# Half-width masks with a buffer per level, own bodies for the first and last two steps, and a later own router, in a gated-delta attention and mixture-of-experts kernel

## The chip, the cores and the metric

The kernel runs on the 8 cores of one Trainium2 chip. Each core computes one of the eight sequences of the batch (256 tokens of 256 features) and no core waits for another. The metric is the device time in microseconds of the slowest core. A core has TensorE (PE, matmuls; its weight loads are PEld), VectorE (DVE), ScalarE (ACT), GpSimd (POOL) and SyncE (SP, which here only issues transfers). Each engine runs its own queue in order, and the queues meet only at semaphores.

## The reference

```python
xn = layernorm(x)                                  # x: 8 x 256 x 256
# attention branch: 16 key heads, 32 value heads, head size 128
q, k, v = silu(causal_conv4(xn @ W_qkv)); z = xn @ W_z
beta = sigmoid(xn @ W_b); decay = exp(-exp(A_log) * softplus(xn @ W_a + dt_bias))
for t in range(256):                               # per value head
    state = state * decay[t]
    delta = (v[t] - k[t] @ state) * beta[t]
    state = state + outer(k[t], delta)
    o[t] = q[t] @ state                            # q, k normalized
y = o * silu(z); y = y * rsqrt(mean(y * y) + 1e-6) * norm_w
s = y @ W_out.T
# mixture of experts: 8 experts, top 2
probs = softmax(gelu(xn @ rw1) @ rw2); wgt, idx = top_k(probs, 2)
for e in range(8):
    Ye = gelu(xn @ w1[e] + b1[e]) @ w2[e] + b2[e]
    Ce = gelu(b1[e]) @ w2[e] + b2[e]
    out += active(e, k) * wgt[k] * where(idx[k] == e, Ye, Ce)   # k = 0, 1
return x + s * silu(out)
```

`active(e, k)` is whether any token of the whole batch of eight sequences chose expert e as its k-th. So each core also routes the tokens of the seven other sequences, and only counts them.

## The kernel before

The work is a software pipeline of 18 steps (`drive`, `STEPS = NJ + LAG`). Step s starts key head s (its two value heads go together), inverts the matrix of head s-1, and solves and projects head s-2; `at_lag(n, stage)` runs a stage for the head that is n behind. Beside this, odd step 2e+3 runs the second layer of expert e (`product`), even step 2e+2 its bias-only part (`bias_only`), every step from 1 to 16 four column blocks of a first layer (`hidden`), and even steps 2 to 14 the layer norm, transpose and router of another sequence (the `pair_` stages). Each engine has one body for even steps and one for odd steps, which is nothing but a list of stages in the order in which the engine runs them. These lists are written by hand, and they are the only thing that sets the order; no scheduler moves anything.

What happens to one head, with the names that the rows show:

- Lag 0: `project_z`, `project_qk`, `project_v` (PE into `z_out_ps`, `qk_ps`, `v_ps`); `newest` on ACT and six `conv` taps on DVE; `silu`; `squares` and `square_sums`; `qk_hi` on ACT and `qk_lo` on POOL; `decays` on DVE (a scan over `decay_rows`, which a transfer brings); `E_strict` on POOL; `similarities` and `cross_similarities` on PE.
- Lag 1: `matrix_MA` (four DVE instructions into `M_A`) needs the similarities and E_strict. In this text a step begins where these four begin. `A_hi` on ACT releases `level_start`, then come seven levels. At level k DVE multiplies `inv_B` by a 0/-1 mask into `neg_P` (`mask`), PE updates `inv_B` and then `inv_BT_XT` with it (`level`), and ACT copies `inv_BT_XT` to `BT_XT` (`grow`). `unfold` and the last `grow` write `XT_final`.
- Lag 2: `solve`, `D_hi`, `residual`, `correct`, `D_lo`, `cross`, `right_side`, and the same again for the second chunk; `outputs`; `gated` (DVE, `yT`); `y_square` (ACT); `y_square_sums` (PE); `y_mean` (DVE, `y_mean_sq_eps`); `rms` (POOL, two powers into `y_rms`); `out` (PE) and `add` (DVE), once per value head.

The mask is nonzero in one half of the columns: at level k, in those whose bit k is 0. Before, it is nevertheless 128 columns wide for each of four units (64 at the last level), and there is a single buffer for it:

```python
n = x.j * NLEV + k
ready(dve, s_B, n)
for w in range(2):
    before(dve, s_Z[w], n)      # PE has read neg_P of the level before
wd = width(k)                   # 128, at the last level 64
v.tensor_tensor(nP[:, :, 0:wd], b_B[:, :, 0:wd], ...)
```

Ahead of the steps, ACT runs `early_head(0)`, `xT_hi(0)`, the copy of the decay and beta rows, `router_hidden(0)` and `decays_a`; PE runs the own router (`router(0)`, `logits(0)`) before the first projection.

## Time and profile before

| | us |
|---|---|
| median of 2 runs | 454.42 (449.3 to 459.55) |
| the profiled execution | 454.71 |
| its span on the slowest core, core 6 | 452.6 |
| spans of the eight cores | 445.5 to 452.6 |
| PE busy on core 6 | 385.0 (85%) |
| DVE busy | 361.5 (80%) |
| ACT busy | 351.3 (78%) |
| POOL busy | 322.0 (71%) |

The profile is of one execution, on its slowest core. The first `matrix_MA` begins at 37.9 us and the last, the sixteenth, at 413.1, so that 15 steps of about 25 us lie between, with a start of 38 us ahead of them and an end of 40 us behind. Busy shares are means over all of it; inside a step the engines are closer to full than the table shows. PE's busy time is modelled and holds some waiting.

### The profile page before, as it was taken

The numbers are of one execution on the slowest core, as the hardware profiler recorded it, in microseconds if no ns is written. First come the engines' busy times: TensorE is split into PE (matmuls) and PEld (weight loads), VectorE is DVE, ScalarE is ACT, GpSimd is POOL, SyncE is SP. The second block draws the span as 40 slices with busy tenths as digits, with TensorE's granted clock in tenths as the row PEclk, the third lists the DMA queues.
The fourth block names the chain that finished last, engine by engine and source line by source line (L and its number), as shares of the span: only waits on it lengthen the run. The fifth ranks groups of instructions, "written<-read, shape, count | busy, mean of one in ns | idle before, by whom it ended". The sixth has DMA issues, their size and how long they took to land. (4 is left out here: it accounts for less than half of the span.)

```text
span 452.6 us, 11895 instructions; the slowest of 8 cores (445.5 to 452.6 us)
## 1 busy us (share of the span) xinstructions
PE 385.0 (85%) x4122; PEld 328.7 (73%) x4122; DVE 361.5 (80%) x859; ACT 351.3 (78%) x752; POOL 322.0 (71%) x313
## 2 busy tenths in 40 slices
PE   0736788999889988799889988999889988997985
PEld 0524667898779877598778976898779877795773
DVE  3378889888998796587997789888998799998534
ACT  2787799687978887668896879687978889787722
...
GB/s 170 236 41 257 226 93 166 283 118 48 142 202 238 50 76 227 158 124 49 122 299 164 48 42 301 178 67 49 193 227 164 49 190 34 2 2 1 1 2 23
DMA packets 19035, 57.30 MB, mean 127 GB/s; under 512 B 2264, under 2 KB 6816, under 8 KB 16928
## 3 DMA queue, kind: packets, MB, share of 16 engines
...
## 5 line engine op out<-in xcount | busy, mean ns | idle before, releaser
L1157 DVE TENSOR_TENSOR neg_P<-inv_B,level_masks 128x512 f16<-128x512 f32 (+1 forms) x112 | 72.3, 646 | 20.9 <-PE inv_B L1522 11.3
L510 POOL TENSOR_TENSOR expert_lo<-expert_raw,expert_hi 128x512 f16<-128x512 f32 x64 | 74.7, 1188 | 1.0 <-ACT expert_hi L651 1.0
L770 ACT CAST BT_XT<-inv_BT_XT 128x384 f16<-128x384 f32 x160 | 69.5, 494 | 7.1 <-PE inv_BT_XT L1548 6.6
L572 POOL TENSOR_TENSOR y_rms<-y_mean_sq_eps,minus_half 128x2 f32<-128x2 f32 x32 | 36.5, 1154 | 50.8 <-DVE y_mean_sq_eps L1186 50.8
L497 POOL TENSOR_TENSOR w_lo<-w_raw,w_hi 128x512 f16<-128x512 f32 x48 | 54.7, 1162 | 15.0 <-ACT w_hi L644 14.8
L1087 DVE SCALAR_TENSOR_TENSOR conv<-qk_ps,conv_w,conv 128x255 f32<-128x255 f32 (+2 forms) x96 | 41.6, 474 | 1.2 <-ACT conv L716 0.8
L1087 DVE SCALAR_TENSOR_TENSOR conv<-v_ps,conv_w,conv 128x255 f32<-128x255 f32 (+2 forms) x96 | 41.6, 475 | 0.9
L1059 DVE TENSOR_TENSOR hidden_lo<-hidden,hidden_hi 128x256 f16<-128x256 f32 x64 | 38.1, 597 | 3.2 <-ACT hidden_hi L698 3.1
L1626 PE MATMUL z_out_ps<-w_out_scaled,yT 128*128 128x256 f32 x128 | 35.1, 398 | 5.9 <-DVE attn_sum L1199 5.5
L1539 PE MATMUL inv_B<-neg_P,BT_XT 128*128 128x128 f16 (+1 forms) x320 | 31.2, 217 | 9.1 <-DVE neg_P L1157 6.7
L1424 PE MATMUL expert_ps<-expert_hi,hidden_hi 128*128 128x256 f16 x128 | 34.9, 273 | 0.0
L1424 PE MATMUL expert_ps<-expert_hi,hidden_lo 128*128 128x256 f16 x128 | 34.9, 273 | 0.0
L1424 PE MATMUL expert_ps<-expert_lo,hidden_hi 128*128 128x256 f16 x128 | 34.9, 273 | 0.0
L695 ACT ACTIVATE hidden<-expert_ps,b 128x256 f32<-128x256 f32 x64 | 30.5, 477 | 4.1 <-PE expert_ps L1406 2.9
L1548 PE MATMUL inv_BT_XT<-BT_XT,neg_P 128*128 128x192 f16 x256 | 32.3, 250 | 0.0
L1539 PEld LDWEIGHTS inv_B<-neg_P,BT_XT 128*128 128x128 f16 x320 | 21.1, 99 | 15.3 <-DVE neg_P L1157 13.0
L1199 DVE SCALAR_TENSOR_TENSOR attn_sum<-z_out_ps,y_rms,attn_sum 128x256 f32<-128x256 f32 x62 | 26.8, 472 | 6.0 <-PE z_out_ps L1626 6.0
L552 POOL TENSOR_TENSOR M_lo<-M_A,M_hi 128x512 f16<-128x512 f32 x16 | 18.5, 1155 | 18.2 <-ACT M_hi L759 18.2
L1406 PE MATMUL expert_ps<-xT_hi,expert_hi 128*128 128x256 f16 x128 | 24.5, 273 | 7.1 <-ACT hidden L695 5.5
L698 ACT CAST hidden_hi<-hidden 128x256 f16<-128x256 f32 x64 | 25.9, 405 | 5.1
L1626 PEld LDWEIGHTS z_out_ps<-w_out_scaled,yT 128*128 128x128 f32 x128 | 22.4, 195 | 9.5 <-issue 7.4
L1130 DVE SCALAR_TENSOR_TENSOR M_A<-qk_ps,beta_scaled,E_incl_strict 128x256 f32<-128x256 f32 x64 | 26.4, 473 | 2.2 <-POOL E_incl_strict L532 1.4
...
## 6 DMA issues: line engine op xcount, KB each, us to landing
...
decay_rows<-decay_scratch SPq DMA_DIRECT2D x16, 256.0 KB, 12.9
w_out_raw<-in_wattn SPq DMA_DIRECT2D x16, 256.0 KB, 6.3
...
x_other<-in_x SPq DMA_DIRECT2D x7, 256.0 KB, 16.8
```

The costliest lines, as they stand in the source:

```text
L497: g.tensor_tensor(wl[:, h % HRING, cols], wraw[:, h % HRAW, cols], wh[:, h % HRING, cols], ALU.subtract).then_inc(s_wlo, 1)
L510: g.tensor_tensor(el[:, u % ERING, cols], eraw[:, u % ERAW, cols], eh[:, u % ERING, cols], ALU.subtract).then_inc(s_elo, 1)
L572: g.tensor_tensor(yr[x.p][:, :, w], yme[:, :, w], mhalf[:, 0:2], ALU.pow).then_inc(s_yr, 1)
L695: a.activation(g32[:, n % 2], hid_ps, ACT.Gelu, bias=b1[:, n:n + 1]).then_inc(s_g32, 1)
L770: a.copy(XX[(k + 1) % 2][:, 2 * w:2 * w + 2], b_X[:, 2 * w:2 * w + 2, 0:P + HALF]).then_inc(s_X, 1)
L1059: v.tensor_tensor(gl[:, n % IC], g32[:, n % 2], gh[:, n % IC], ALU.subtract).then_inc(s_gl, 1)
L1087: ins = v.scalar_tensor_tensor(cv[:, m, old:], raw_ps[half][:, m % 2 * T:(m % 2 + 1) * T - old], cw[:, n:n + 1], cv[:, m, old:], ALU.mult, ...
L1157: v.tensor_tensor(nP[:, :, 0:wd], b_B[:, :, 0:wd], nmask[:, k:k + 1, 0:wd].to_broadcast([P, 4, wd]), ALU.mult).then_inc(s_nP, 1)
L1424: last = mm(eout[:, t, :], x[:, k, t * P:(t + 1) * P], w[:, slot, k * H:(k + 1) * H], start=(k == 0 and m == 0 and t == 0), stop=(k == IC ...
L1539: last = mm(b_B[:, u, 0:wd], left, nP[:, u, 0:wd], start=False, stop=(k == NLEV - 2), skip_group_check=True)
L1548: last = mm(b_X[:, u, 0:P + HALF], nP[:, u, :], old[:, u], start=False, stop=False, skip_group_check=True)
L1626: last = mm(rows(b_z)[:, ch, :], yT[x.p][:, w, ch * P:(ch + 1) * P], wos[:, x.p, w * H:(w + 1) * H], start=True, stop=True)
```

## The change

1. `mask` reads and writes only the columns whose bit k is 0 (`lower_cols`; 256 elements a partition instead of 512 at levels 0 to 5, as runs of 2^k), into a buffer of its own per level. The buffers are zeroed once by POOL. It waits for `inv_BT_XT` updates of the same level one head back, no longer for those of the level before.
2. `level` updates `inv_B` in those columns only: 64 columns per matmul instead of 128 at levels 0 to 4, 32 instead of 64 at level 5, with stepped operands. The update of `inv_BT_XT` uses the whole buffer as weights, as before.
3. The first two steps and the last two have bodies of their own on ACT, DVE, POOL and PE. Those of the even and odd steps between are in another order.
4. The own router runs in step 0, behind the decays on ACT and behind `project_qk` on PE; ACT transposes x (`xT_hi(0)`) before it rounds the first head's weights.
5. `x_other` has one buffer instead of two, so its load waits for the transposes of the pair before; `R1` lies in `level_masks`, and the decay and beta rows lie in `y_squares` (the rows after the change show these names).

```diff
-        xo = ring("x_other", 2, [P, NT, H])
+        xo = sb("x_other", [P, NT, H])
-        nP = sb("neg_P", [P, 4, P], F16)
+        nP = ring("neg_P", NLEV - 1, [P, 4, P], F16) + [sb("neg_P_last", [P, 4, HALF], F16)]
...
+        def lower_cols(a, k):
+            return a.rearrange("p u (b two t) -> p u b two t", two=2, t=2 ** k)[:, :, :, 0, :]
...
             def load_pair(s):
                 p = pair_of(s + 1)
                 if p is not None:
-                    before(sp, s_tr, p - 1)
+                    before(sp, s_tr, p)
...
+            for k in range(NLEV):
+                g.memset(nP[k][:], 0.0).then_inc(s_zero, 1)
...
             def mask(x, k):
                 for w in range(2):
-                    before(dve, s_Z[w], n)
-                wd = width(k)
-                v.tensor_tensor(nP[:, :, 0:wd], b_B[:, :, 0:wd], nmask[:, k:k + 1, 0:wd].to_broadcast([P, 4, wd]),
+                    spare(dve, s_Z[w], n, NLEV)
+                blocks = P // 2 ** (k + 1)
+                v.tensor_tensor(lower_cols(nP[k][:], k) if k < NLEV - 1 else nP[k][:].unsqueeze(2), lower_cols(b_B[:], k),
...
             def level(x, k):
-                    wd = width(k + 1)
+                    blocks = P // 2 ** (k + 1) if k < NLEV - 2 else 1
-                            last = mm(b_B[:, u, 0:wd], left, nP[:, u, 0:wd], start=False, stop=(k == NLEV - 2), skip_group_check=True)
+                            last = mm(lower_cols(b_B[:, u:u + 1, :], k)[:, 0, 0:blocks], left, lower_cols(nP[k][:, u:u + 1, :], k)[:, 0, 0:blocks],
+                                      start=False, stop=(k == NLEV - 2), skip_group_check=True)
```

The new order of the PE's odd step, whole, since the prediction speaks of it (`at_lag` written as a prefix number):

```text
0 project_z, 2 solve 0, product 0, 1 level_start, 2 residual 0, 0 project_qk, 2 correct 0, 1 level 0,
product 1, 2 cross, 1 level 1, 0 project_v, 2 solve 1, 1 level 2, product 2, 2 residual 1, product 3,
1 level 3, 2 correct 1, 0 v_to_tokens, hidden 0, 2 outputs, 0 square_sums, 1 level 4, hidden 1,
2 y_square_sums, hidden 2, 2 out 0, 1 level 5, hidden 3, 2 out 1, 1 level 6, 0 similarities,
0 cross_similarities
```

In the same notation, the beginning of DVE's second step and PE's next-to-last step, whole:

```text
DVE, step 1:  route part 0, 1 matrix_MA, route part 1, route part 2, 1 mask 0, 1 end_decay, 1 mask 1, ...
PE, step 16:  2 solve 0, bias_only, 2 residual 0, hidden 0, 2 correct 0, 1 level_start, 2 cross, hidden 1,
              2 solve 1, 2 residual 1, 1 level 0, 2 correct 1, 2 outputs, 1 level 1, 1 level 2, hidden 2,
              1 level 3, 2 y_square_sums, 1 level 4, 2 out 0, 1 level 5, hidden 3, 2 out 1, 1 level 6, counts
```

In step 17 PE's list is that of the odd step before, without the stages that have nothing to do. In step 1, DVE before ran route part 2 only behind mask 4. In an odd step of PE before, `square_sums` stands behind level 3, `outputs` behind `v_to_tokens`, and `similarities` behind `hidden 1`; `level 6` is last in both step kinds.

ACT in the start, from its first rounding on (the `y_squares` rows of now are the `a_b_rows` and `exp_rows` of before), before:

```order
L644 CAST w_hi<-w_raw 128x512 x3
L637 CAST xT_hi<-qk_ps 128x2x2x128
L828 COPY a_b_rows<-v_ps 64x256
L656 ACT_TABLE_LOAD
L656 ACTIVATE router_hidden<-expert_ps 128x256
L670 ACTIVATE exp_rows<-a_b_rows 32x256
L671 ACT_TABLE_LOAD
L671 ACTIVATE exp_a<-small_inputs 32x1
L673 ACTIVATE exp_rows<-exp_rows 32x256
L674 ACTIVATE exp_rows<-a_b_rows 32x256
L685 ACT_TABLE_LOAD
L685 ACTIVATE gelu_b<-b 128x64
```

and now:

```order
L687 CAST xT_hi<-qk_ps 128x2x2x128
L694 CAST w_hi<-w_raw 128x512 x3
L878 COPY y_squares<-v_ps 64x256
L720 ACTIVATE y_squares<-y_squares 32x256
L721 ACTIVATE exp_a<-small_inputs 32x1
L723 ACTIVATE y_squares<-y_squares 32x256
L724 ACTIVATE y_squares<-y_squares 32x256
L728 ACT_TABLE_LOAD
L728 ACTIVATE decay_rows_cut<-y_squares 32x256
L730 ACT_TABLE_LOAD
L730 ACTIVATE decay_rows_cut<-decay_rows_cut,neg_exp_a 32x256
L706 ACT_TABLE_LOAD
```

`xT_hi` moved ahead of the first `w_hi` rounding, and the router's hidden layer and the gelu of b1, with their table load, moved from ahead of `decay_rows_cut` to behind it.

POOL, from an even step's powers of `rms` to the end of that step, before:

```order
L572 TENSOR_TENSOR y_rms<-y_mean_sq_eps,minus_half 128x2 x2
L552 TENSOR_TENSOR M_lo<-M_A,M_hi 128x512
L532 TENSOR_TENSOR E_incl_strict<-E_incl_strict,small_inputs 128x512
L510 TENSOR_TENSOR expert_lo<-expert_raw,expert_hi 128x512 x2
L527 TENSOR_TENSOR k_norm<-qk_square_sums,plus_half 128x2
```

and now:

```order
L578 TENSOR_TENSOR y_rms<-y_mean_sq_eps,minus_half 128x2 x2
L533 TENSOR_TENSOR k_norm<-qk_square_sums,plus_half 128x2
L516 TENSOR_TENSOR expert_lo<-expert_raw,expert_hi 128x512
L558 TENSOR_TENSOR M_lo<-M_A,M_hi 128x512
L538 TENSOR_TENSOR E_incl_strict<-E_incl_strict,small_inputs 128x512
```

`E_strict`, for which the next step's `matrix_MA` waits, moved from third to last.

DVE, in an odd step, from the addition of the expert's output to `y_mean`, before:

```order
L1071 SCALAR_TENSOR_TENSOR ffn_sum<-expert_ps,gate,ffn_sum 128x256 x2
L1157 TENSOR_TENSOR neg_P<-inv_B,level_masks 128x512
L1094 TENSOR_SCALAR qk_square_sums<-qk_ps 128x4
L1180 TENSOR_TENSOR yT<-z_out_ps,silu_zT 128x512
L1059 TENSOR_TENSOR hidden_lo<-hidden,hidden_hi 128x256
L1099 RECIPROCAL k_inverse_square_sum<-qk_square_sums 128x2
L1101 TENSOR_SCALAR q_eps<-qk_square_sums 128x2
L1157 TENSOR_TENSOR neg_P<-inv_B,level_masks 128x512
L1059 TENSOR_TENSOR hidden_lo<-hidden,hidden_hi 128x256
L1186 SCALAR_TENSOR_TENSOR y_mean_sq_eps<-z_out_ps,q_eps 128x4
L1119 SCALAR_TENSOR_TENSOR E_incl_strict<-decay_rows,level_masks 128x512
```

and now:

```order
L1190 SCALAR_TENSOR_TENSOR ffn_sum<-expert_ps,gate,ffn_sum 128x256 x2
L1238 SCALAR_TENSOR_TENSOR E_incl_strict<-decay_rows,level_masks 128x512
L1278 TENSOR_TENSOR neg_P<-inv_B,level_masks 128x16x16
L1301 TENSOR_TENSOR yT<-z_out_ps,silu_zT 128x512
L1178 TENSOR_TENSOR hidden_lo<-hidden,hidden_hi 128x256
L1278 TENSOR_TENSOR neg_P<-inv_B,level_masks 128x8x32
L1213 TENSOR_SCALAR qk_square_sums<-qk_ps 128x4
L1307 SCALAR_TENSOR_TENSOR y_mean_sq_eps<-z_out_ps,q_eps 128x4
```

The scan of the decays (the row that writes `E_incl_strict`) moved from behind `y_mean` to ahead of the gate `yT`, and the masks write 256 elements a partition.

## Rows read from the trace of the kernel before

**Rows 1.** Spans and granted TensorE clock by core
```profile
core 6: 452.6 us, clock 0.968
core 7: 448.1 us, clock 0.964
```

**Rows 2.** Stretches: us, busy (instructions) of PE, PEld, DVE, ACT, POOL; clock; DMA
```profile
186.50:215.00 28.50, 24.72 (x257) 22.09 (x257) 19.51 (x45) 19.86 (x43) 19.07 (x20) 0.94 0.53 114
...
265.00:289.40 24.40, 21.62 (x234) 18.09 (x231) 22.82 (x55) 20.97 (x46) 20.43 (x20) 1.00 0.68 197
289.40:314.00 24.60, 23.82 (x282) 21.55 (x281) 19.67 (x46) 20.12 (x44) 19.81 (x20) 1.00 0.39 98
...
413.00:431.00 18.00, 14.65 (x175) 11.87 (x173) 11.95 (x31) 13.31 (x33) 7.34 (x7) 1.00 0.01 2
```

**Rows 3.** DVE groups: line, shapes, count; busy, mean ns; idle before
```profile
L1157 DVE TENSOR_TENSOR neg_P<-inv_B,level_masks 128x512 f16<-128x512 f32 x96 | 65.7, 684 | 20.4 <-PE inv_B L1522 11.3 <-PE inv_BT_XT L1546 5.2 <-PE inv_BT_XT L1548 3.4
...
L1157 DVE TENSOR_TENSOR neg_P<-inv_B,level_masks 128x256 f16<-128x256 f32 x16 | 6.6, 414 | 0.5 <-PE inv_BT_XT L1550 0.5
```

**Rows 4.** PE timeline in an odd step: start us, us, instruction
```profile
295.95 0.39 PE L1539 MATMUL inv_B<-neg_P,BT_XT 128*128 128x128 f16 x4
296.17 0.49 PE L1548 MATMUL inv_BT_XT<-BT_XT,neg_P 128*128 128x192 f16 x4
...
310.60 0.28 PE L1539 MATMUL inv_B<-neg_P,BT_XT 128*128 128x64 f16 x4
310.71 0.28 PE L1550 MATMUL inv_BT_XT<-BT_XT,neg_P 128*128 128x64 f16 x4
```

**Rows 5.** PE and ACT timelines in the start
```profile
7.88 1.08 PE L1338 MATMUL qk_ps<-small_inputs,x_normed 128*128 128x128 f32 x4 [7.88 <-DVE x_normed L936]
...
9.88 1.66 ACT L644 CAST w_hi<-w_raw 128x512 f16<-128x512 f32 x3 [7.87 <-DMA w_raw<-in_wattn]
11.45 0.57 ACT L637 CAST xT_hi<-qk_ps 128x512 f16<-128x512 f32 x1
...
14.39 0.37 ACT L828 COPY a_b_rows<-v_ps 64x256 f32<-64x256 f32 x1 [2.37 <-PE v_ps L1344]
...
16.07 0.39 ACT L656 ACTIVATE router_hidden<-expert_ps 128x256 f32<-128x256 f32 x1
...
26.23 0.83 ACT L716 ACTIVATE conv<-qk_ps,conv_w 128x256 f32<-128x256 f32 x2
```

**Rows 6.** DVE timeline: where steps 1 and 2 begin
```profile
37.90 1.66 DVE L1130 SCALAR_TENSOR_TENSOR M_A<-qk_ps,beta_scaled,E_incl_strict 128x256 f32<-128x256 f32 x4 [1.39 <-POOL E_incl_strict L532]
...
61.13 1.65 DVE L1130 SCALAR_TENSOR_TENSOR M_A<-qk_ps,beta_scaled,E_incl_strict 128x256 f32<-128x256 f32 x4
```

**Rows 7.** POOL group of the memsets at the start
```profile
L581 POOL MEMSET XT_final<- 128x512 f16 x2 | 1.0, 523 | 0.0
```

**Rows 8.** DVE and POOL timeline at the end of an even step
```profile
282.18 0.16 DVE L1186 SCALAR_TENSOR_TENSOR y_mean_sq_eps<-z_out_ps,q_eps 128x4 f32<-128x4 f32 x1
...
282.42 2.48 POOL L572 TENSOR_TENSOR y_rms<-y_mean_sq_eps,minus_half 128x2 f32<-128x2 f32 x2 [0.85 <-DVE y_mean_sq_eps L1186]
284.87 1.15 POOL L552 TENSOR_TENSOR M_lo<-M_A,M_hi 128x512 f16<-128x512 f32 x1
285.99 1.45 POOL L532 TENSOR_TENSOR E_incl_strict<-E_incl_strict,small_inputs 128x512 f32<-128x512 f32 x1
```

**Rows 9.** SP, PE and DVE timelines: a load of x_other and its neighbours
```profile
268.27 0.88 SPq L429 DMA_DIRECT2D x_other<-in_x  x1
269.19 0.71 SPq L433 DMA_DIRECT2D decay_rows<-decay_scratch  x1
...
285.03 0.66 PE L1338 MATMUL expert_ps<-small_inputs,x_other 128*128 128x128 f32 x4 [0.33 <-ACT hidden L695]
...
308.78 1.23 DVE L1119 TENSOR_TENSOR_SCAN E_incl_strict<-decay_rows,level_masks 128x512 f32<-128x512 f32 x1
```

**Rows 10.** DMA issues of the page: KB each, median us to landing
```profile
decay_rows<-decay_scratch SPq DMA_DIRECT2D x16, 256.0 KB, 12.9
```

495 lines of the change are left out of this document (371 added, 124 removed).

## The prediction

> **What bounds the kernel now.** I read the spans of the cores first, then the busy time of every engine in stretches of one step, then the groups of instructions, and only then the timelines of one even and one odd step. The core spans say what a change can be measured against: the profiled core needed 452.6 us where its neighbour of the same die needed 448.1 [rows 1], and the reason stands in the stretches: the one from 186.5 to 215 ran at a granted clock of 0.94 of 2.4 GHz on the mean, so partly at 1.2, and took 28.5 us for a step that elsewhere takes 24.6 [rows 2]. So some 4.5 us of this profile are a stretch at half clock, which needs no change to go away.
>
> In the stretches every engine is close to full, and a different one in each kind of step. The even step (265.0 to 289.4) has DVE at 22.82 of 24.4 us with PE at 21.62; the odd one (289.4 to 314.0) has PE at 23.82 of 24.6 us and DVE at 19.67 [rows 2]. So even steps are set by DVE with what it waits for, and odd ones by PE. A saving on DVE is worth something in even steps only, one on PE mainly in odd steps. The last two steps are another thing: 18.0 and 21.6 us (the rest of the span from 431) in which nobody is above 81% busy in the first, so there a chain of latencies counts.
>
> **The masks.** A mask of 512 elements takes 684 ns, one of 256 (today's last level) 414 ns, so six of seven masks per head get 0.27 us shorter [rows 3]: 1.62 us of DVE per step, 25.9 us over 16 heads. The 20.4 us that DVE stood idle ahead of its 96 long masks (0.21 us each) were partly waits for the `inv_BT_XT` matmuls, which the buffers per level remove (the 5.2 and 3.4 us in that row). No row shows a mask with stepped operands; the bounds are 414 ns (as if dense) and 684 ns (as if nothing were halved), and I take 414, since the existing short mask, which already skips half of each unit, is the nearest row.
>
> **The matmuls of the levels.** Four `inv_B` matmuls of 128 columns hold PE for 0.22 us (295.95 to 296.17), four of 64 columns for 0.11 us (310.60 to 310.71) [rows 4]. Levels 0 to 4 thus save 0.11 us each and level 5, from 64 to 32 columns, at most half of that: 0.6 us of PE per step. Here too no row shows a stepped destination; the bounds are 0.6 and 0. The rows are all of contiguous columns; I take 0.6. The Trainium skill ("Advanced Engine Details and Errata", section PSUM Cachelines) says that non-contiguous access to PSUM significantly slows down matmuls, and that every two consecutive elements should be contiguous. That speaks against this edit, above all at level 0, where single columns alternate. By it level 0 would save nothing, which in the seven odd steps would add 7 x 0.11 = 0.8 us to the sum below.
>
> **Even steps.** If DVE alone counted, 1.62 us would go. But the next step's `matrix_MA` also waits for `E_strict`, and this is now the last of five stages behind `rms` on POOL. From `y_mean` (282.18) to the powers is 0.24 us, the powers take 2.48, `M_lo` 1.15, `E_strict` 1.45 [rows 8]; the other two are one power (at most half of 2.48) and one difference of 128x512 as `M_lo` is, 1.15. That is 7.7 us at most from `y_mean` to `matrix_MA`; I take 7.3, as consecutive instructions start a little before the one ahead has ended (284.87 plus 1.15 is later than 285.99). Today `y_mean` comes 17.2 us into the step. In its new place it has six short masks ahead instead of five long ones (2.48 against 3.42 us) and the decay scan (1.23 us [rows 9]) as well, 0.3 us more; five masks that no longer wait 0.21 us each give back 1.0, and PE, whose `outputs` must come first, four times 0.11. So `y_mean` at about 16.1 us and the step at 23.4: 1.0 us saved, with bounds of 0 and 1.6.
>
> **Odd steps.** PE saves the 0.6 us, and it stood unbusy for 0.8 us of 24.6 [rows 2]. In its new list `outputs` no longer stands behind `square_sums`, so the chain from `outputs` by `y_mean`, the powers, `add`, `out` to the last level starts earlier, and those gaps should close. DVE's 1.62 us are hidden there, since it has 4.9 us of slack; if PE ever waited for DVE they would be worth something. I take 1.4 us, with bounds of 0.6 and 2.2.
>
> Steps 2 to 15 are seven pairs: 7 x (1.0 + 1.4) = 16.8 us, bounds 4.2 and 26.6.
>
> **The start.** `xT_hi` stands at 11.45 behind the rounding of the first weights, which waited for its transfer until 9.88; PE's transposes, its input, ended at 8.96, so it moves up by some 2.3 us. The router's hidden layer ends 1.7 us behind the copy of the decay rows (16.46 against 14.76) and leaves the path [rows 5]. The gelu of b1 and some table loads go from there too. I have no rows for them here; they lie in the 9.8 us between the router's end and the first `conv` at 26.23 [rows 5], and I bound their part by a quarter of that, 2.5 us. That is 4 to 6.5 us for the decays. Step 1 begins at 37.90, having waited for `E_strict` [rows 6]; ahead of that POOL now has all four expert differences instead of two (2.3 us more), whose rounding on ACT also precedes the silus, and PE has the router between its projections. I take 5 us, bounds 2 and 6.5. The seven memsets (six of 0.52 us and a half one, 3.4 us [rows 7]) run behind the first `w_lo` on POOL, which then waits for the second `w_hi` rounding, an ACT instruction that today follows the row at 26.23; even 5 us earlier that leaves them covered. Uncovered they would cost 3.4 us.
>
> **Step 1 and the end.** Step 1 takes 23.2 us (37.90 to 61.13 [rows 6]). Its masks save 1.6 us, but two parts of the own routing now stand ahead of the first mask: 1.5 us, bounds 0 and 3. In step 17 PE's list is the same stage by stage, so its 21.6 us stay. In step 16 the levels are a chain, where six shorter masks would show, but level 6 now waits behind both `out` stages, and so behind `rms`: 0.5 us saved, bounds -1 and 2.
>
> **The sum.** 454.7 (the profiled time, 2.1 over its span and within 0.3 of the median of the runs) less 5, 1.5, 16.8 and 0.5, that is 23.8, gives 430.9 us, and I say 431. All upper bounds together (38.1 us, and the 4.5 us of half clock gone) would be 412, all lower ones (5.2 us) 449.5.
>
> **Rival 1, stepped operands cost as much as whole ones.** Then the levels' columns save nothing on PE and the masks nothing on DVE, and only the order and the waits are left. Even steps gain 0, odd steps 0.8: 5.6 + 7 = 12.6 us saved, 442 us. For it: no row shows such a pattern. Against it: today's short mask already skips 64 of every 128 columns, and its 256 elements less are 1.05 ns each.
>
> **Rival 2, POOL's tail sets both halves.** If `y_mean` in even steps comes no earlier than today's 17.2 us, `matrix_MA` follows at 24.5 and the even step gains nothing, with the odd one at its lower bound of 0.6. Then 4.2 + 7 = 11.2 us are saved, 443.5 us. For it speaks that the scan and one more mask moved ahead of `y_mean`; against it that the queues run ahead of each other, so that an odd step can take back what an even one lost.
>
> **Rival 3, slower: the single `x_other` buffer.** Its load is first in an odd step's list on SP and is issued today at 268.27, in the even step before, with the decay rows right behind it (269.19). Now it waits for that step's transposes at 285.03, and the decay rows, w_out and weights are queued behind it on SP: 16.8 us later [rows 9]. The scan on DVE was at 19.4 us of the odd step (308.78) and now stands ahead of `yT`, with what is ahead of it run without a wait about 11 us in, at some 300. From 286.6 that leaves 13.4 us for the landing, where the median over the run is 12.9 [rows 10]. Each microsecond above 13.4 is a wait of DVE in six odd steps, and behind it `E_strict`, `yT` and all else. From 17.4 us of landing on, the 24 us are used up and it gets slower; at 21 us it would be 6 x 7.6 = 46 us lost against 24 won, 477 us. Against it: the six loads would come in a calmer moment than today's, since the weights are no longer ahead of them.
>
> **A fourth case, more than I take:** both kinds of step near their upper bounds, 418 us.
>
> **How the numbers follow.** The forecast with its neighbourhood (424 to 437) gets 0.50, the fourth case 0.16, rival 1 0.12, rival 2 0.13, small gains between 445 and the old time 0.06, rival 3 0.03. A measurement can tell about 2% from no change, so faster means below 445.3 and slower above 463.5. Rivals 1 and 2 are faster too by this bound, but close to it, and I count a fifth of them as no change: faster 0.85, within 2% 0.12, slower 0.03. The range runs from 417, which takes in the fourth case, to 446, which takes in both rivals.
>
> **What would show it.** Masks of 414 ns at every level, or longer ones at levels 0 to 2, decide rival 1 on DVE; the distance from four `inv_B` matmuls to the next instruction (0.11 or 0.22 us), level by level, decides it on PE. The first `M_A` at about 33 us shows the start. An even step of 23.4 and an odd one of 23.2 us show the rest, with DVE waiting for `E_strict` at the end of even steps. A wait of DVE's scan for `decay_rows` would be rival 3. The forecast is wrong if the pair is not between 45.5 and 48 us, or if the half-clock stretches change in number.

## The result and the profile after

The changed kernel takes **467.9 us** (median of 11 runs, 463.7 to 470.7) against 451.9 for the kernel before (10 runs): a ratio of 1.035, interval 1.030 to 1.039. It is slower, where the prediction said 431 us. The profiled execution took 466.0 us and its page is that of core 2, with a span of 463.8. (Here and below the medians are of all executions of a kernel; the ratios leave out those in the slower of its two states, in which one die needs longer at a lower clock, or the time is over 1.5% above the fastest.)

The spans by core of the kernel after, against [rows 1]:

```profile
core 0: 449.9 us, clock 0.965
core 1: 458.6 us, clock 0.951
core 2: 463.8 us, clock 0.942
...
core 6: 463.6 us, clock 0.949
core 7: 450.6 us, clock 0.966
```

Before, seven of eight cores lay between 445.5 and 448.8 us and one at 452.6. After, three lie near 450 and five between 456 and 464. The time is that of the slowest core, so two questions have to be kept apart: why even the fastest core is no faster than before, and why others are slower still. The profiled execution flatters the changed kernel a little: over eleven executions its fastest core has a median of 453.4 us and its slowest 465.5, where the kernel before has 444.8 and 448.9 over 27 executions of a later comparison. The distance from the first `M_A` of one step to that of the next, in us, worked out from the timelines of each core, shows both:

```
                    first M_A  step 1   2     3     4     5    6    7    8     14   15   rest
before, core 7        37.6      23.7  24.6  24.8  24.7  24.7 24.4 24.7 24.4   25.1 24.9  41.6
after,  core 0        40.1      22.7  25.2  23.8  26.0  23.8 26.1 23.8 26.1   24.9 25.0  38.8
after,  core 2        36.5      28.3  29.6  23.8  26.0  23.8 26.0 24.0 31.1   24.9 25.1  39.7
```

(Steps 9 to 13, left out, repeat the pairs within 1.4 us.) Four things are to be seen: the start is later on core 0, an odd step is 0.9 us shorter, an even one, from step 4 to step 12, 1.4 to 1.7 us **longer**, and steps 1, 2 and 8 of core 2 are 4 to 6 us longer than those of core 0.

**The masks did what was forecast on VectorE.** The group of the kernel after on core 0, against [rows 3]:

```profile
L1278 DVE TENSOR_TENSOR neg_P<-inv_B,level_masks 128x256 f16<-128x256 f32 x96 | 40.1, 418 | 11.8 <-PE inv_B L1719 6.2 <-PE inv_B L1736 4.8
```

96 masks at 418 ns, where they took 684: 25.6 us of VectorE gone. The idle time ahead of them is 11.8 us on this core; the 20.4 us of [rows 3] are those of core 6, and on core 7, which had no long step, it was 15.9 before. Rival 1 is refuted on VectorE. On TensorE the products with columns two apart and further, against [rows 4]; the last of these groups is the one whose columns alternate singly:

```profile
L1736 PE MATMUL inv_B<-neg_P,BT_XT 128*128 128x64 f16 x256 | 20.5, 193 | 5.3 <-DVE neg_P L1278 2.2 <-ACT BT_XT L820 1.6
...
L1736 PE MATMUL inv_B<-neg_P,A_hi 128*128 128x64 f16 x64 | 6.2, 240 | 0.3 <-DVE neg_P L1278 0.3
```

The 256 matmuls of levels 1 to 4 held TensorE for 26.6 us before (the same groups of core 7) and 20.5 now. Those of level 0 took 6.5 us before and take 6.2: nothing, or nearly so. The Trainium skill ("Advanced Engine Details and Errata", section PSUM Cachelines) says that every two consecutive elements should be contiguous; by that rule level 0 saves nothing, and the trace agrees, 240 ns per matmul against 225 before. The same section of the Trainium skill says that any non-contiguous access slows matmuls down significantly, and there the measurement differs: with the columns in runs of two and more a matmul of 64 columns took 193 ns, as long as the contiguous ones of 64 columns took at level 5 before (193 ns).

**The end of an even step** is where the time is lost. VectorE and GpSimd of core 2 from 344 us; the columns are start, duration, engine, line, operation, names, shapes:

```profile
345.39 0.69 DVE L1062 TENSOR_TENSOR xoT_lo<-expert_ps,xoT_hi 128x512 f16<-128x512 f32 x1 [1.17 <-ACT xoT_hi L687]
346.00 1.52 DVE L1178 TENSOR_TENSOR hidden_lo<-hidden,hidden_hi 128x256 f16<-128x256 f32 x1
347.44 0.86 DVE L1320 SCALAR_TENSOR_TENSOR attn_sum<-z_out_ps,y_rms,attn_sum 128x256 f32<-128x256 f32 x2
348.23 1.87 DVE L1228 TENSOR_TENSOR beta_scaled<-gin_beta_cols,k_inverse_square_sum 128x4 f32<-128x4 f32 x1
...
350.29 1.66 DVE L1249 SCALAR_TENSOR_TENSOR M_A<-qk_ps,beta_scaled,E_incl_strict 128x256 f32<-128x256 f32 x4
...
344.86 1.16 POOL L558 TENSOR_TENSOR M_lo<-M_A,M_hi 128x512 f16<-128x512 f32 x1
345.98 1.26 POOL L538 TENSOR_TENSOR E_incl_strict<-E_incl_strict,small_inputs 128x512 f32<-128x512 f32 x1
347.18 0.60 POOL L481 DMA_DIRECT2D w_hi<-in_wattn  x1
347.80 2.27 POOL L503 TENSOR_TENSOR w_lo<-w_raw,w_hi 128x512 f16<-128x512 f32 x2
```

`beta_scaled` multiplies 4 elements per partition and took 1.87 us. It took 143 ns on the mean in the kernel before. It began while GpSimd was in its pair of `w_lo` and ended at 350.10, with that pair (350.07). `hidden_lo` above it, 0.41 us elsewhere, ends 0.28 us after `E_strict` does. Both have two inputs in SBUF; `attn_sum`, `xoT_lo` and the masks, with one of two inputs in PSUM, show no such thing. `E_strict`, on which rival 2 and the prediction rested, is done at 347.24, 3 us before `M_A`: it is not what `M_A` waits for.

**Step 1** shows the same on the five slow cores. VectorE and GpSimd of core 2, then VectorE of core 0:

```profile
41.32 5.15 DVE L1120 TENSOR_TENSOR own_second<-own_second,small_inputs 128x16 f32<-128x16 f32 x1
...
41.80 4.48 POOL L516 TENSOR_TENSOR expert_lo<-expert_raw,expert_hi 128x512 f16<-128x512 f32 x4
```
```profile
44.96 0.17 DVE L1120 TENSOR_TENSOR own_second<-own_second,small_inputs 128x16 f32<-128x16 f32 x1
```

The two groups of cores differ in when GpSimd's row begins. On the five slow cores it begins 0.48 us after the instruction (41.80 against 41.32) and the instruction ends with the row. On the three others GpSimd first waits 0.4 to 1.0 us for the transfer of `expert_raw`, so that its row begins 0.8 to 1.4 us after the instruction, which is then through.

**The start.** The prediction wanted the first `M_A` at 33 us; it comes at 36.5 to 40.9, and at 39.9 on core 7. SyncE's queue and VectorE of that core:

```profile
21.05 0.34 SPq L454 DMA_DIRECT2D decay_scratch<-decay_rows_cut  x1
...
29.35 0.34 SPq L439 DMA_DIRECT2D decay_rows<-decay_scratch  x1
...
34.75 1.22 DVE L1238 TENSOR_TENSOR_SCAN E_incl_strict<-decay_rows,level_masks 128x512 f32<-128x512 f32 x1 [6.77 <-DMA decay_rows<-decay_scratch]
```

The decay chain is 4.3 us earlier, as forecast (its store goes out at 21.05 against 25.31 in the kernel before). But the store of 32 KB then takes 7.2 us to land, where it took 1.5, and the load of the rows waits for it. On the same core GpSimd issued two transfers shortly before the store:

```profile
18.05 0.31 POOL L594 MEMSET neg_P_last<- 128x256 f16 x1
18.31 0.76 POOL L481 DMA_DIRECT2D w_hi<-in_wattn  x1
19.06 0.54 POOL L492 DMA_DIRECT2D expert_hi<-in_wffn  x1
```

These two transfers, 896 KB together, went out at 13.7 and 14.5 in the kernel before. Now seven memsets stand ahead of them. Whether the two transfers are what holds the store is tested below.

### The profile page after: what moved, and what is told of

Same layout as the page of the kernel before. It is cut to its first block and busy times, and to the rows that moved or that the text cites. A ratio compares the mean times of both kernels' runs of the same rounds, so it can differ in the third digit from the quotient of the medians.

```text
span 463.8 us, 11898 instructions; the slowest of 8 cores (449.9 to 463.8 us)
## 1 busy us (share of the span) xinstructions
PE 390.0 (84%) x4122; PEld 323.8 (70%) x4122; DVE 356.2 (77%) x859; ACT 350.0 (75%) x753; POOL 317.7 (68%) x320
## 3 DMA queue, kind: packets, MB, share of 16 engines
q1 hardware_dynamic: 14800, 43.16, 36.2%
## 5 line engine op out<-in xcount | busy, mean ns | idle before, releaser
L820 ACT CAST BT_XT<-inv_BT_XT 128x384 f16<-128x384 f32 x160 | 70.4, 506 | 13.7 <-PE inv_BT_XT L1746 7.3
L516 POOL TENSOR_TENSOR expert_lo<-expert_raw,expert_hi 128x512 f16<-128x512 f32 x64 | 77.8, 1238 | 0.0
L578 POOL TENSOR_TENSOR y_rms<-y_mean_sq_eps,minus_half 128x2 f32<-128x2 f32 x32 | 25.5, 811 | 41.0 <-DVE y_mean_sq_eps L1307 40.3
L1278 DVE TENSOR_TENSOR neg_P<-inv_B,level_masks 128x256 f16<-128x256 f32 x96 | 40.2, 419 | 14.9 <-PE inv_B L1736 7.6
L1178 DVE TENSOR_TENSOR hidden_lo<-hidden,hidden_hi 128x256 f16<-128x256 f32 x64 | 40.2, 630 | 5.5 <-ACT hidden_hi L748 5.2
L1824 PE MATMUL z_out_ps<-w_out_scaled,yT 128*128 128x256 f32 x128 | 36.4, 410 | 2.7 <-DVE attn_sum L1320 2.4
L745 ACT ACTIVATE hidden<-expert_ps,b 128x256 f32<-128x256 f32 x64 | 30.7, 479 | 9.6 <-PE expert_ps L1603 9.4
L538 POOL TENSOR_TENSOR E_incl_strict<-E_incl_strict,small_inputs 128x512 f32<-128x512 f32 x16 | 20.3, 1266 | 21.7 <-DVE E_incl_strict L1238 21.7
L804 ACT CAST A_hi<-M_A 128x512 f16<-128x512 f32 x16 | 9.9, 618 | 27.7 <-DVE M_A L1249 27.7
L1736 PE MATMUL inv_B<-neg_P,BT_XT 128*128 128x64 f16 (+1 forms) x320 | 25.4, 193 | 5.9 <-ACT BT_XT L820 1.6
L1603 PE MATMUL expert_ps<-xT_hi,expert_hi 128*128 128x256 f16 x128 | 25.5, 282 | 4.9 <-ACT hidden L745 4.1
L1824 PEld LDWEIGHTS z_out_ps<-w_out_scaled,yT 128*128 128x128 f32 x128 | 23.2, 201 | 7.6 <-issue 5.4
## 6 DMA issues: line engine op xcount, KB each, us to landing
expert_raw<-in_wffn SPq DMA_DIRECT2D x16, 1024.0 KB, 14.5
```

Of the source, the lines that this page charges most:

```text
L516: g.tensor_tensor(el[:, u % ERING, cols], eraw[:, u % ERAW, cols], eh[:, u % ERING, cols], ALU.subtract).then_inc(s_elo, 1)
L745: a.activation(g32[:, n % 2], hid_ps, ACT.Gelu, bias=b1[:, n:n + 1]).then_inc(s_g32, 1)
L820: a.copy(XX[(k + 1) % 2][:, 2 * w:2 * w + 2], b_X[:, 2 * w:2 * w + 2, 0:P + HALF]).then_inc(s_X, 1)
L1178: v.tensor_tensor(gl[:, n % IC], g32[:, n % 2], gh[:, n % IC], ALU.subtract).then_inc(s_gl, 1)
L1278: v.tensor_tensor(lower_cols(nP[k][:], k) if k < NLEV - 1 else nP[k][:].unsqueeze(2), lower_cols(b_B[:], k), lower_cols(nmask[:, k:k + 1, ...
L1603: last = mm(hid_ps, w[:, slot, kk * I + k * P:kk * I + (k + 1) * P], x[:, kk, :], start=(m == 0 and kk == 0), stop=(m == 2 and kk == KH - 1))
```

## The experiments

Each ratio is to the kernel before on the same chip. "Undisturbed" is the shortest span of the eight cores in the profiled execution (before: 445.5), "slowest" the longest. The expectations name theories by letters. L is that rows of GpSimd instructions hold small VectorE instructions, Q that GpSimd's transfers hold the store; what another letter stands for, each expectation says.

### beta_scaled one place earlier

```
 even step, VectorE
   at_lag(0, scales)
+  at_lag(0, beta_scaled)
   ...
   at_lag(2, add, 1)
-  at_lag(0, beta_scaled)
   pair_logits(s)
```

> The changed kernel with one line moved: in the even step VectorE forms beta_scaled right behind the scales, as the odd step does, and not behind the last add of the step. Theory L (a VectorE instruction whose two inputs both lie in SBUF does not run while GpSimd goes through a row of instructions without a pause; beta_scaled, 4 elements, took 1.87 us at 348.23 and ended with GpSimd's w_lo pair at 350.07): its time falls to 0.15 to 0.7 us, even steps go from 26.1 to about 24.4, seven of them give 11 to 12 us, and the time against the kernel before comes to about 456 us (ratio 1.01). Rival X (the end of the even step is held by another chain, xT_hi, xoT_lo, router_hidden and the projected pair, and the next M_A only seems to wait for beta_scaled): even steps shorten by less than 0.5 us, time 464 to 468. Rival S (beta_scaled waits for its own semaphores, the readers of the last step's values): it stays long in the new place, and what follows it is late too, time 468 to 475.

Measured: 463.2 us, ratio 1.023 (1.016 to 1.030); undisturbed 444.8, slowest 460.8. VectorE at the end of an even step on core 1:

```profile
275.74 0.17 DVE L1228 TENSOR_TENSOR beta_scaled<-gin_beta_cols,k_inverse_square_sum 128x4 f32<-128x4 f32 x1
...
282.72 0.87 DVE L1249 SCALAR_TENSOR_TENSOR M_A<-qk_ps,beta_scaled,E_incl_strict 128x256 f32<-128x256 f32 x2
```

Even steps from the fourth to the twelfth went from 26.1 to 24.2 us on every core and odd ones from 23.8 to 24.0: that is theory L, and rivals X and S are refuted. Over the steps from the third on it makes 5 x 1.9 less 6 x 0.2, some 8 us, and the fastest core did gain 8.2 (453.4 to 445.2, medians over the executions). It is not the 12 expected, as only five of the seven even steps had the long `beta_scaled` on every core. The time gained only 4.7 us, since the slowest core has other troubles (below).

### GpSimd's row moved instead

```
 odd step, GpSimd
   cast_head(s + 2)
+  at_lag(1, M_lo)
   head_lo(s + 1, 0)
   head_lo(s + 1, 1)
   cast_expert(s + 1)
-  at_lag(1, M_lo)
```

> The changed kernel with GpSimd's list of the odd step changed alone: M_lo stands ahead of the two w_lo parts and the expert weight's transfer, so that GpSimd has nothing to run between the end of an even step and M_hi of the next. VectorE's list is not touched, beta_scaled stays the last but one of the even step. Theory L: beta_scaled takes 0.15 us at its old place, hidden_lo ahead of it may stay at 1.5 us (GpSimd's E_strict is still beside it), even steps shorten by 1.6 to 1.9 us and the time comes to about 456 us, if the w_lo parts that now come some 5 us later in the odd step hold nobody. Rival S (its own semaphores) and rival X (another chain sets the end): beta_scaled still takes 1.87 us, or it is short and the step does not change; time 466 to 470.

Measured: 471.2 us, ratio 1.038 (1.029 to 1.048). VectorE's list is untouched, and on core 3:

```profile
288.60 1.53 DVE L1178 TENSOR_TENSOR hidden_lo<-hidden,hidden_hi 128x256 f16<-128x256 f32 x1
290.84 0.14 DVE L1228 TENSOR_TENSOR beta_scaled<-gin_beta_cols,k_inverse_square_sum 128x4 f32<-128x4 f32 x1
```

The same instruction at the same place takes 0.14 us when GpSimd has nothing to run, and `hidden_lo` stays at 1.53 beside `E_strict`. That is the cleanest evidence for L: no semaphore and no order on VectorE was changed. The even steps came to 24.3. As a kernel it is worse: GpSimd stands idle for `M_hi` for 5.9 us in most odd steps (4.8 before the edit), has the `w_lo` pair still to run after it, and odd steps take 25.7 to 27.9. The time missed the expected 456 us by 15: the estimate that the late `w_lo` would hold nobody was wrong.

### The routing moved, and the wait that passed on

```
 second step, VectorE
-  route_part(s, 2)
   at_lag(1, mask, 0)
   ...
   at_lag(1, mask, 4)
+  route_part(s, 2)
```

> The changed kernel with the third part of the own routing (route part 2, with own_second) moved back in the second step from ahead of mask 0 to behind mask 4. Theory L: own_second took 5.15 us on five cores because GpSimd ran four expert_lo without a pause beside it; at the new place GpSimd has single instructions and waits, no own_second takes over 1.4 us, the second step takes 22.3 to 22.8 us on all cores instead of 28.3 on five, and the step after loses the half-clock stretch that followed on some cores (29.6 to 30.7 against 25.1). The slowest core gains 5.6 to 10 us: 458 to 462 us. Rival C (the five cores run at half clock there and everything is long, own_second with it): the second step stays at 28 on some cores and the time at 466 to 470.

Measured: 466.6 us, ratio 1.030 (1.022 to 1.037), where 458 to 462 was expected. No `own_second` takes over 1.2 us now, but on core 2 the next VectorE instruction with two SBUF inputs is, and GpSimd's row beside it is 41.90 to 46.39:

```profile
42.49 4.08 DVE L1257 TENSOR_TENSOR end_decay_scaled<-E_incl_strict,beta_scaled 128x2 f32<-128x2 f32 x1
```

The second step took 25.3 to 29.1 us. So I moved that one too, behind mask 3 with `M_A_cross`:

> The changed kernel with VectorE's second step alone changed: the own routing's third part behind mask 4, and end_decay_scaled with M_A_cross behind mask 3, so that no VectorE instruction whose two inputs both lie in SBUF is reached while GpSimd goes through its row of four expert_lo. The run with the routing alone moved showed the wait passing on to the next such instruction: end_decay_scaled, 2 elements, took 4.08 us (42.49 to 46.57) and ended with GpSimd's row. Theory L (GpSimd's row holds such instructions): no VectorE instruction of the second step takes over 1.5 us, the step takes 22 to 23.5 us on all cores, and the slowest core gains 4 to 7 us: 460 to 463 us. Rival C (TensorE's low granted clock makes the second step long): steps of 27 to 28 us remain although nothing on VectorE is long, 466 to 468 us.

Measured: 466.5 us, ratio 1.033 (1.030 to 1.036). The step took 25.7 us on seven cores and 25.3 on one. The 28.3 are gone, and with them the steps of 27 to 28 us that rival C wanted, but it is not 22 to 23.5: theory L explains 2.6 of the 5 us. TensorE now waits 2.2 to 2.7 us for `M_A_cross` (its `v_ps` is free only then) and up to 2.8 us for a hidden part on ScalarE. The time didn't move, as step 2 took 29.2 to 30.7 us on five cores and 25.2 on three. So a shorter step 1 doesn't by itself make step 2 short.

### GpSimd's transfers behind its row

```
 first step, GpSimd
-  cast_head(s + 2)
-  cast_expert(s + 1)
   ...
   expert_lo(s, 3)
+  cast_head(s + 2)
+  cast_expert(s + 1)
```

> The changed kernel with GpSimd's two casting transfers of the first step (w_hi of head 2, 384 KB, and expert_hi of unit 1, 512 KB, issued at 18.3 and 19.1 behind the memsets) moved behind the four expert_lo, to about 30 us. Theory Q (the decay rows' store, issued at 21.05, lands only after 7.2 us since the transfers of GpSimd fill the DMA engines; before, GpSimd issued them at 13.7 and they were through): the store lands in 1.5 to 2 us, the decay rows' load lands near 28 instead of 34.8, VectorE's scan starts there, and the first M_A comes at 33 to 35 instead of 39.9. The second step may then wait for expert_hi, which lands near 40, so between 1 and 6 us of it reach the end: 462 to 467 us. Rival (the store is slow by itself, whatever runs beside it): landing stays at 7 us, first M_A at 39.9, time 467 to 470.

Measured: 467.3 us, ratio 1.033 (1.025 to 1.042). On core 2:

```profile
21.22 0.34 SPq L454 DMA_DIRECT2D decay_scratch<-decay_rows_cut  x1
...
23.11 0.34 SPq L439 DMA_DIRECT2D decay_rows<-decay_scratch  x1
```
```profile
28.57 1.72 DVE L1238 TENSOR_TENSOR_SCAN E_incl_strict<-decay_rows,level_masks 128x512 f32<-128x512 f32 x1 [0.42 <-DMA decay_rows<-decay_scratch]
...
32.56 2.35 DVE L1228 TENSOR_TENSOR beta_scaled<-gin_beta_cols,k_inverse_square_sum 128x4 f32<-128x4 f32 x1
```

Theory Q holds: the store lands in 1.5 us, the load now follows it by 1.9 us instead of 8.3, and the first `M_A` came at 35.4 to 36.3 us on all cores. Some 2.2 us of the gain went to another `beta_scaled` beside a row of GpSimd. The rest went in step 1, which took 28.4 to 30.5 us: on core 2 GpSimd waits 6.9 us in it for `expert_hi`, which now lands later. The time is just above the 462 to 467 expected.

### Repairs together

`expert_hi` ahead of the memsets, `w_hi` behind the row, and the edits above:

> The changed kernel with beta_scaled behind the scales in the even steps, the second step's VectorE order of the run above, and GpSimd's expert_hi of unit 1 issued ahead of the memsets (w_hi of head 2 behind the expert_lo row of the first step). By the theory of GpSimd's rows and of the store behind its transfers the gains add up: 11 to 12 us of the even steps, 5 to 6 of the second step, 3 to 5 of the start, so 467.9 less 20 to 23 gives 445 to 448 us, and down to 440 if the half-clock stretches behind the long second step go too. If the waits only pass on to later instructions: 455 to 460 us.

Measured: 461.7 us, ratio 1.023 (1.020 to 1.027); undisturbed 442.2, slowest 458.4. The expectation was missed by 14 us. The undisturbed core did gain 7.7 us, but step 1 took 25.2 to 31.4. Waits passed on again, and to an instruction of another kind: `q_eps`, which multiplies 2 elements of one SBUF tensor by a constant, took 3.25 us beside GpSimd. The first `M_A` came at 37.4 to 38.2. VectorE and the end of GpSimd's row on core 2:

```profile
34.05 3.25 DVE L1220 TENSOR_SCALAR q_eps<-qk_square_sums 128x2 f32<-128x2 f32 x1
...
36.11 1.16 POOL L503 TENSOR_TENSOR w_lo<-w_raw,w_hi 128x512 f16<-128x512 f32 x1
```

### The masks alone, and the orders alone

The kernel before with the buffers per level, the stepped operands, one `x_other` buffer and the shared scratch buffers that make room, in its own orders; and the changed kernel with whole masks and products.

> The kernel before with the half-width masks alone: a buffer per level, the stepped matmul operands, the memsets behind GpSimd's two transfers of the first step (where it had idled 12 us), one x_other buffer and the shared scratch buffers that make room; all orders are those of before. Theory M (the masks' 1.62 us of VectorE and TensorE's 0.6 us a step lie on the path, as the prediction had them): each step from the third on falls from 24.5 to 23.3 to 23.9 us, 435 to 445 us. Rival N (something else ends last in each step, ScalarE's copies between the levels or GpSimd, or the two-input instructions now meet GpSimd's rows): the steps stay within 0.2 us of 24.5, 448 to 453 us.

> The changed kernel with full-width masks and full-width products of them again, in its own orders. Where the masks' time lies on the path, odd steps go from 23.8 to about 25 us and even ones from 26.1 to about 27, and the time from 468 to 480 to 490 us. Where the ends of the steps are set by beta_scaled behind GpSimd's w_lo pair (its end follows GpSimd, not the masks), the even steps stay at 26.1 to 26.5, the odd ones grow by 0.5 to 1 us, 470 to 476 us.

Measured: the masks alone 455.0 us, ratio 1.007 (1.005 to 1.010); the orders alone 475.9 us, ratio 1.052 (1.047 to 1.057). One even and one odd step by stretches (us; busy time of PE, PEld, DVE, ACT, POOL; clock; DMA). In this order: before, core 7; masks alone, core 2; after, core 0; `beta_early`, core 1; orders alone, core 2:

```profile
258.31:282.73 24.42, 21.64 (x236) 18.11 (x234) 22.83 (x55) 20.95 (x46) 20.44 (x20) 1.00 0.73 197
...
sum 49.11, PE 45.56 PEld 39.76 DVE 42.59 ACT 41.06 POOL 40.31; mean PE 22.78 PEld 19.88 DVE 21.29 ACT 20.53 POOL 20.16
```
```profile
258.39:282.63 24.24, 21.48 (x236) 17.86 (x233) 20.98 (x55) 20.86 (x46) 20.55 (x20) 1.00 0.53 146
282.63:306.78 24.15, 23.57 (x286) 21.13 (x284) 18.35 (x47) 20.13 (x44) 19.59 (x20) 1.00 0.57 152
sum 48.39, PE 45.05 PEld 38.99 DVE 39.32 ACT 40.99 POOL 40.14; mean PE 22.53 PEld 19.50 DVE 19.66 ACT 20.50 POOL 20.07
```
```profile
sum 49.86, PE 45.88 PEld 38.54 DVE 41.16 ACT 40.75 POOL 39.59; mean PE 22.94 PEld 19.27 DVE 20.58 ACT 20.38 POOL 19.79
```
```profile
sum 48.36, PE 45.69 PEld 38.66 DVE 40.40 ACT 40.88 POOL 39.42; mean PE 22.84 PEld 19.33 DVE 20.20 ACT 20.44 POOL 19.71
```
```profile
sum 50.81, PE 46.75 PEld 39.26 DVE 43.83 ACT 40.97 POOL 39.59; mean PE 23.38 PEld 19.63 DVE 21.92 ACT 20.48 POOL 19.80
```

The masks take 3.3 us of VectorE out of a pair and the pair gets **0.72 us** shorter. TensorE is busy 45 to 47 of 48 to 51 us in all five, and only 0.5 us of that went with the masks. The even step, which I had called VectorE's, went from 24.42 to 24.24 with VectorE's busy time down from 22.83 to 20.98: nearly 2 us of VectorE's time bought 0.2. In the changed orders the masks are worth 0.95 us a pair (50.81 to 49.86) and 8.0 us of the whole. And the new orders, with `beta_scaled` repaired, give 48.36, the same as the old orders with the masks: they brought nothing in these steps.

The traces show a part of why. Ahead of the `inv_B` matmuls of levels 1 to 4 TensorE had stood idle 7.6 us for the mask and 1.2 us for `BT_XT`, ScalarE's copy between the levels (core 7, all heads). With the masks alone it stands 0.7 us for the mask and 4.0 us for `BT_XT` (core 2): the wait passed on to the next engine. No run shortened ScalarE's copies or TensorE's work, so what sets the regular steps stays open.

The masks alone were slower than before, and outside both ranges expected, for another reason. Their first `M_A` came at 40.1 to 40.7 us against 37.2 to 38.1. VectorE and GpSimd on core 1:

```profile
14.80 3.73 DVE L979 TENSOR_SCALAR y_squares<-y_squares,small_inputs 32x256 f32<-32x256 f32 x1 [2.04 <-ACT y_squares L832]
```
```profile
15.25 2.88 POOL L595 MEMSET neg_P<- 128x512 f16 x6
18.04 0.34 POOL L595 MEMSET neg_P_last<- 128x256 f16 x1
```

The instruction is the first of the decay chain and took 0.34 us before; it ends 0.15 us after the memsets. So I moved the memsets to the very start:

```
 GpSimd, start
   g.memset(mhalf[:], -0.5)
+  for k in range(NLEV):
+      g.memset(nP[k][:], 0.0)
   pool.wait_ge(s_cst, 2)
```

> The kernel before with the half-width masks alone, and the memsets of their buffers at the very start of GpSimd's list, where it waited 3.8 us for the first statistics, in place of 15.3 to 18.4 us. In the run of the masks alone a VectorE instruction of the decay chain with its operands in SBUF (32x256) took 3.73 us beside that row of memsets (0.34 in the kernel before) and the first M_A came at 40.5 us against 37.6. Theory L (GpSimd's row holds it, memsets too): the instruction is back at 0.34 us, the first M_A at 37.5 to 38, and the time 3 us below the run of the masks: 450 to 453 us, ratio 0.995 to 1.003. Rival (the shared scratch buffer of the a and b rows makes that instruction slow): first M_A stays at 40.5, 454 to 456 us.

Measured: **451.5 us, ratio 0.999 (0.998 to 1.001)**; undisturbed 439.4, slowest 446.6. The instruction takes 0.34 us again (14.28), the first `M_A` comes at 37.3 to 38.1, and the time is 3.5 us below the masks alone, as theory L had it. The fastest core gained 5.3 us on that of the kernel before (439.5 against 444.8, medians over all executions), about what 0.72 us in each of seven pairs gives; the slowest gained nothing (449.4 against 448.9).

> The run of the masks with early memsets, and ScalarE's two first tasks exchanged as in the changed kernel: xT_hi ahead of the three w_hi casts. The casts took 9.9 to 11.5 us and xT_hi stood behind them, though its transposes were done at 9.4. Expected: the decay chain and with it the first M_A 1 to 1.7 us earlier (36 to 36.8), where the decay rows' store then doesn't meet GpSimd's transfers, which end near 24; the steps stay at 24.2: 449 to 452 us, ratio 0.99 to 1.0. Rival: the store, issued at 23.7 in place of 25.3, waits for those transfers and the start gains under 0.5 us.

Measured: 450.6 us, ratio 0.998 (0.995 to 1.000). The first `M_A` came at 35.8 to 36.2 on four cores and 37.0 to 37.8 on the others. A gain of 0.2%, which its interval just fails to separate from none.

### The second step run by the odd body

> The changed kernel with its second step run by the body of the odd steps (of the changed kernel) on all five lists, in place of a body of its own. In its own body ScalarE goes between the functions of the expert's hidden layer and of the silus five times, where an odd step does so twice (table loads of 1.28 us at 40.94, 43.68, 53.70, 58.01 and 60.22 against two), and TensorE waits 2.6 us for a hidden part. With VectorE's long waits of that step taken out the step still took 25.7 us. Theory T (the table loads and the waits behind them make the second step long and let TensorE's clock fall): steps 1 and 2 take 22.5 to 24 and 24.5 to 26 us, few half-clock stretches between 50 and 100 us, 456 to 462 us. Rival R (VectorE's routing beside GpSimd's row is all of it): since the odd body also has route part 2 early, the step stays at 27 to 28.5 us, 465 to 469 us.

Measured: 467.6 us, ratio 1.035 (1.032 to 1.037). The second step took 27.9 to 35.6 us, and the time is rival R's. It tells less than I meant, as the odd body also puts the routing beside GpSimd's row: on core 5 a routing instruction of 16 elements was held for 7.19 us, until the last of seven GpSimd instructions in a row had ended. With the two other repairs:

> The changed kernel with three edits: beta_scaled behind the scales in the even steps, the second step run by the odd body, the memsets at the start of GpSimd's list (so that its two transfers are issued at 14.4 us and end near 24). Theories L, Q and T together: even steps 24.2, the second step 23 to 24, the first M_A at 36 to 38: 445 to 452 us, ratio 0.985 to 1.0. If the second step keeps its 28 us and its half-clock stretches: 457 to 460 us.

Measured: 454.5 us, ratio 1.008 (1.004 to 1.011), between the two ranges expected; undisturbed 440.0, slowest 449.9; even steps 24.2, first `M_A` at 34.0 to 37.2, step 1 still 25.8 to 31.3. VectorE and GpSimd on core 5:

```profile
42.64 1.24 DVE L1141 SCALAR_TENSOR_TENSOR own_probs<-own_first,own_probs 128x16 f32<-128x16 f32 x1
43.92 0.17 DVE L1118 TENSOR_REDUCE own_second_prob<-own_probs 128x2 f32<-128x16 f32 x1
44.12 1.14 DVE L1119 TENSOR_TENSOR own_second<-own_probs,own_second_prob 128x16 f32<-128x16 f32 x1
45.29 1.08 DVE L1120 TENSOR_TENSOR own_second<-own_second,small_inputs 128x16 f32<-128x16 f32 x1
```
```profile
42.69 1.15 POOL L503 TENSOR_TENSOR w_lo<-w_raw,w_hi 128x512 f16<-128x512 f32 x1
44.08 1.15 POOL L564 TENSOR_TENSOR cross_lo<-M_A_cross,cross_hi 128x512 f16<-128x512 f32 x1 [0.23 <-ACT cross_hi L814]
45.19 4.49 POOL L516 TENSOR_TENSOR expert_lo<-expert_raw,expert_hi 128x512 f16<-128x512 f32 x4
```

Here each routing instruction with two SBUF inputs costs one GpSimd instruction, about 1.1 us, and the reduction between them, with one input, 0.17. Mask 1 comes 6 us after mask 0, and TensorE waits 5.2 us for it. Step 2, though, took 24.1 to 24.5 us on all cores behind this long step 1, where it took 25.1 to 30.7 in the changed kernel. So the long second steps don't come from the length of the first; they went with the second step's own body, and why is open.

> The kernel of the run above (three edits, second step run by the odd body) with one more: in the odd body the own routing's third and fourth part stand behind mask 4 and behind the square sums, as in the kernel before, and no longer behind M_A_cross, beside GpSimd's w_lo, M_lo, cross_lo and expert_lo. In the run above each small routing instruction there took 0.8 to 1.2 us (0.17 alone), mask 1 was reached 6 us after mask 0, TensorE waited 5.2 us for it, and the second step took 25.8 to 31.3 us. Theory L (those waits are all of it, the rest follows from TensorE's clock falling): the second step takes 22.5 to 24 us on all cores and the time falls by 3 to 6 us to 449 to 451 us. Theory T (table loads and other waits of the second step matter too; the odd body has two loads): the step comes below the 25.7 us that the changed kernel's own body kept with its routing out of the way. If neither: it stays above 25.7.

Measured: 457.9 us, ratio 1.011 (1.006 to 1.016), slower in place of faster. Step 1 took 24.7 to 25.0 us on seven cores. That is 0.7 to 1.0 us below `step1_fix`, so in step 1 the other waits of its own body (table loads among them) cost no more than about that. But the odd body also carries the other tokens' routing, in step 15, and that took 28.7 to 30.4 us instead of 25.0. With only the own routing late:

> The run above with the routing of the other tokens, in step 15, back where the changed kernel has it; the own routing, in step 1, stays behind mask 4 and the square sums. In the run above step 1 took 24.7 to 25.0 us on seven of eight cores (25.8 to 31.3 with the routing early), but step 15 took 28.7 to 30.4 us in place of 25.0, on all cores. If placement beside GpSimd's row is what decides in both steps: step 1 stays at 24.7 to 25, step 15 is back at 25.0, and the time falls by 4 to 5 us: 451 to 454 us, ratio 0.998 to 1.004. If the long step 15 came from elsewhere: 457 to 459 us.

Measured: **450.2 us, ratio 0.998 (0.995 to 1.002)**; undisturbed 436.3, slowest 447.9; step 1 23.9 to 25.2, step 15 25.0 to 25.1. The places of two pieces of code on VectorE, with nothing added or removed, are worth 4.3 us against `after_mended` and 7.7 against `mended_route`. This version has the whole change in it but for the second step's own body and the places of `beta_scaled`, the own routing and the memsets, and it stands where the kernel before stood. No version tried beats the kernel before by more than its interval.

## Why the prediction was wrong

It failed in its **even steps** first, in what it said sets their length and in what it let pass at their end; then in the start and in step 1, and in the size of the odd steps.

- **Masks, 1.62 us of VectorE a step: right** (684 to 418 ns, all levels). Rival 1 was rightly given little.
- **TensorE's columns, 0.6 us a step: 0.25** by the stretches (45.56 to 45.05 a pair), 0.43 by the groups of `inv_B` matmuls (6.8 us over 16 heads). Level 0 saves next to nothing, and so does level 5 (4.5 to 4.1 us over all heads).
- **"Even steps are set by DVE": wrong.** I took the engine with the largest busy share (22.82 of 24.4) as the one that sets the length, though TensorE stood at 21.62 beside it. The masks alone, with nearly 2 us less of VectorE there, shortened the step by 0.2 us. Some of the busy time was waiting besides: in the even step of core 7 instructions like `hidden_lo` (up to 0.9 us where it takes 0.41 alone) ran 1.4 us longer in all than at their shortest.
- **Even step 23.4: it was 26.1.** The step of the working that failed is "the next step's `matrix_MA` also waits for `E_strict`": it did in the kernel before, once, for 1.39 us at the start of step 1, and it is not what it waits for after. Two moves together decided, and I costed both at nothing: the scales left their place just ahead of `beta_scaled`, which stayed last but one, and GpSimd's list now reaches the next step's `w_lo` pair while VectorE is still there. The price is 1.7 us of `beta_scaled` in five of the seven even steps (on two cores in a sixth), from neither a queue nor a semaphore: with either of the two moves undone (`beta_early`, `pool_gap`) it is gone. The kernel before had GpSimd in a pair as well, at no cost. Its rows suggest why, though no run tested it (core 7; GpSimd's pair ran from 280.75 to 283.20, so I estimate the boundary of its two near 281.97):

```profile
281.86 0.26 DVE L1101 TENSOR_SCALAR q_eps<-qk_square_sums 128x2 f32<-128x2 f32 x1
282.03 0.15 DVE L1109 TENSOR_TENSOR beta_scaled<-gin_beta_cols,k_inverse_square_sum 128x4 f32<-128x4 f32 x1
```

  `q_eps` took 0.26 us (0.15 alone) and ended near the boundary, and `beta_scaled` went with it.
- **Odd step 23.2: it was 23.8**, a gain of 0.9 where I took 1.4, within my bounds. The pair is 49.9 against the 46.6 that 23.4 and 23.2 make, outside the 45.5 to 48 that I had set as the test.
- **The start, first `M_A` at 33: it was 36.5 to 40.9.** The decay chain moved by 4.3 us, as worked out. That the memsets are covered was true of GpSimd's next computation and false of the two transfers queued behind them, which then met the 32 KB store (7.2 us against 1.5; `casts_late` shows it). The working had named `w_lo` as what follows the memsets, and not the transfers.
- **Step 1, 21.7: it was 22.3 to 22.7 on three cores and 28.3 on five.** I had allowed 3 us for the routing ahead of the first mask. On the five it cost 5. Step 2 then took 29.6 to 30.7 on three of the five and 25.1 on the other two.
- **The end: right in size.** From the last `M_A` on it is 39.4 us against 40.0 before (medians of the eight cores), where I had 0.5 saved.
- **Rivals 2 and 3** did not happen: `y_mean` came 16.9 us into the even step (I had 16.1) but GpSimd's tail ended 3 us ahead of `M_A`; the scan's only long wait for the decay rows on core 0 was that of the start, 7.3 us. The `x_other` load landed in 2.8 us. I gave "slower" 0.03, all on rival 3. The outcome was slower by a mechanism that was not in the list.
- **Two readings.** The 4.5 us that the stretch from 186.5 to 215 took too long are not all half clock: at a mean clock of 0.94 at most 1.7 us of it can be, and in the trace TensorE stands still for 3.0 us at 192 us, waiting for nothing that the profile names. And the fourth case, with both kinds of step at their upper bounds and the rest as taken, gives 454.7 - 26.6 - 7.0 = 421 us, not 418.

Where the time went on the slowest cores: the profiled executions differ by 11.2 us in span (core 2 against core 6). By their steps that is 5.1 in step 1, 4.7 in step 2 and some 2.5 in steps 3 to 13, less 1.4 in the start. In steps 3 to 13 the long `beta_scaled` of core 2 stands against two steps of core 6 that were long before (26.6 and 29.1). Step 8 of core 2, 31.1 us, belongs to what the last section says of TensorE.
